# Key rows at partition 6r+i and queries picked by 24 accumulating products in an eight-core gated cross-attention kernel

## The chip, the cores and the metric

The kernel runs on the 8 NeuronCores of one Trainium2 chip. Each core computes two of the 16 sequences; layer 0 is computed for all 16 on every core, since its softmax and its quantisation mix them. The cores don't exchange data. The metric is the device time of one execution in microseconds (us), that of the slowest core.

## What is computed

Four layers, each a cross-attention into a context of 1500 tokens and a feed-forward network (FFN), both added to x through tanh gates:

```python
x = x + jnp.tanh(g_xattn[0]) * _L0_xattn_ref(_layernorm(x, axis=-1), ctx_1024, ctx_1024, ...)
x = x + jnp.tanh(g_ffn[0]) * _L0_ffn_ref(_layernorm(x, axis=-1), ...)
...
x = x + jnp.tanh(g_xattn[3]) * _L3_xattn_ref(_layernorm(x, axis=-1), ctx_1024, ctx_1024, ...)
x = x + jnp.tanh(g_ffn[3]) * _L3_ffn_ref(_layernorm(x, axis=-1), ...)
```

Sizes: 16 sequences of 56 tokens, width 128, 16 heads of 8. What matters here is the score product q k^T of layers 1 to 3. Each float32 factor is split into three bf16 parts (the value, the rest, the rest of the rest), and six products of parts are summed. `PRODUCTS = [(0, 0), (0, 1), (0, 2), (1, 0), (1, 1), (2, 0)]` lists them as (query part, key part).

## The kernel before

**Stacked rows.** TensorE contracts over partitions, so all six products are done in one matmul: for a pair of heads (a tile t, 8 of them) the keys stand in `k_rows`, 16 rows (8 numbers of 2 heads) for each product i, at partition 16i + r. That is 96 rows; layer 1 has 12 more for a position bias. The queries stand in a block matrix `qx` in the same order, made per tile.

**Laying the keys.** `lay_keys` (L1359 for layers 1 and 2, L2563 for layer 3) fills `k_rows` by DMAs from SBUF to SBUF that the sync engine (SP) issues: for each half of the heads and each product one DMA of 16 partitions x 4 tiles x 1500 keys in bf16, 187.5 KB, so 12 DMAs for a set of keys. Layers 1 and 2 have two sets each (one a sequence), layer 3 has four (two a sequence). Layer 1's sets are laid during layer 0's attention, layer 2's during layer 1's attention and FFN, layer 3's first during layer 2's FFN and its other three within layer 3's attention, where set 0 must have landed before the first scores and set 1 before the 13th of 48 chunks.

**Picking the queries.** Once the three query parts `q` are there, PE picks the rows of each tile out of them by products with 0/1 tables `k.pick` (made once by `pick_rows` on POOL in layer 0). Two products i share one output of 32 partitions: five matmuls of 32 output rows for each tile, 40 in all (L1541 to L1552 for layers 1 and 2, L2647 to L2657 for layer 3). DVE (L1592, L2692) and ACT (L1571, L2807) then copy the picked rows into `qx`, times the 0/1 column `row_head` that keeps one head of the pair.

**The order around it.** Every engine's program is written out by hand, and stages are Blocks: all engines meet at a Block's end. Layer 0's attention (`layer0_attention`) fills banks of PSUM with projected rows, works on layer 1's keys between, and then runs a loop over 16 sequences in which scores pass PE, DVE (maximum, subtraction), ACT (exponential), POOL (norm), PE (turn). Its score buffers `sc` are a ring of four. Until the loop starts, they hold layer 0's FFN weights (`W0.pack`, L537), which DVE quantises and PE turns (`turn_gate_up`, `turn_down`, L914 to L927). In layer 3 a first Block holds the query work, with POOL preparing constants beside it (L2671 to L2676), and the chunk loop is a second Block.

Of the kernel before, what the change touches and what calls it, by code (L numbers as in the profile page):

```python
# [17 lines left out]
F32 = mybir.dt.float32  # L18
BF16 = mybir.dt.bfloat16
# [65 lines left out]

# [28 lines left out]
def constants():  # L115

    p = np.arange(128)
    c = {}
    c["ident"] = np.eye(128)
    c["group_mask"] = ((p[:, None] % 32) // HD == np.arange(4)[None]).astype(np.float64)  # L120
    r = np.arange(TP)

    ph = np.zeros((128, 2, 2, 128))
    for f in range(2):
        for t in range(HT):
            for h2 in range(2):
                ph[f * HT + t, f, h2] = p // HD == 2 * t + h2
    c["pick_head"] = ph.reshape(128, -1)
    c["first_first"] = np.broadcast_to(8.0 - np.arange(8), (128, 8))
    pair = np.zeros((128, 2))  # L130
    pair[:TP] = r[:, None] // S == np.arange(2)[None]
    c["pair_mask"] = pair
    c["eps"] = np.full((128, 1), EPS)

    c["row_head"] = (p[:, None] // HD) % 2 == np.arange(2)[None]
    c["fold"] = p[:, None] % 32 == np.arange(32)[None]
    return c
# [63 lines left out]
def program(nc, d, out):  # L201

    ctx = ExitStack()
    with ctx:
# [35 lines left out]
        k.pick = sb("pick_rows", [128, 3, HT, 2, 2 * HD], BF16)  # L240
# [216 lines left out]
def layer0_attention(k, scope, P, W0, P2):  # L457
# [21 lines left out]
    sc = k.sb("scores0", [128, RING, HT, S], scope=scope)  # L479
# [36 lines left out]
    W0.take(sc[:].rearrange("p r t s -> p (r t s)"),  # L516
# [12 lines left out]
    with nc.Block() as block:  # L529
        @block.sync  # L530
        def _(sp):
# [6 lines left out]
            P.sync_loads(sp)  # L538
            P.sync_lay(sp, 0)
# [7 lines left out]
        def _(pe):  # L547
# [84 lines left out]
            def turn(b):  # L632

                pe.wait_ge(normed, b + 1)
                for a in range(2):
                    if b >= 1:
                        pe.wait_ge(p_moved, 2 * (b - 1) + a + 1)
                    for t in range(4):
                        ins = pe.transpose(ps[0:S, T_BANK + a, t * 128:(t + 1) * 128], sc[:, b % RING, 4 * a + t, :], k.ident)
                    ins.then_inc(p_turned, 1)  # L640
# [38 lines left out]
        def _(act):  # L679
# [34 lines left out]
            def exp(b):  # L714

                act.wait_ge(shifted, b + 1)
                act.activation(sc[:, b % RING], sc[:, b % RING], ACT.Exp).then_inc(exped, 1)  # L717
# [20 lines left out]
        def _(v):  # L738
# [43 lines left out]
            def shift(b):  # L782
# [7 lines left out]
                v.tensor_tensor(sc[:, b % RING], bank, top[:, b % 2, :].unsqueeze(2).to_broadcast([128, HT, S]),  # L790
                                ALU.subtract).then_inc(shifted, 1)

            def total(b):
# [4 lines left out]
                v.tensor_reduce(sums[:, b % 2, :], sc[:, b % RING], X, ALU.add).then_inc(summed, 1)  # L798
# [40 lines left out]
        def _(pool):  # L839
            def norm(b):  # L840

                pool.wait_ge(inv_done, b + 1)
                pool.tensor_tensor(sc[:, b % RING], sc[:, b % RING],  # L843
# [282 lines left out]
def attention_context(k, scope, layer):  # L1126
# [344 lines left out]
def cross_attention(k, scope, P, upcoming=None):  # L1471
# [64 lines left out]
    def queries_tensor(pe):  # L1536
# [3 lines left out]
        tile = lambda t: ps[:, Q_BANK + t // (HT // 2), t % (HT // 2) * TOK:(t % (HT // 2) + 1) * TOK]  # L1540
# [928 lines left out]
def layer3_context(k, scope):  # L2469
# [94 lines left out]
    def lay_keys(sp, n, part):  # L2564

        sp.wait_ge((rounded + rests[1:])[part], PIECES * (n + 1))
        for i in range(len(PRODUCTS)):
            if PRODUCTS[i][1] == part:
                for h in range(2):
                    sp.dma_start(kx[ROWS * i:ROWS * (i + 1), n % SETS3, h * HT // 2:(h + 1) * HT // 2, 0:KEYS],  # L2570
# [27 lines left out]
def layer3_attention(k, scope, C):  # L2598
# [40 lines left out]
    with nc.Block() as block:  # L2639
        @block.tensor  # L2640
        def _(pe):
# [5 lines left out]
            for t in range(HT):  # L2647
                both, first, second = (k.pick[:, kind, t].rearrange("p i r -> p (i r)") for kind in range(3))
                for c in range(len(PRODUCTS) // 2):
                    p0, p1 = PRODUCTS[2 * c][0], PRODUCTS[2 * c + 1][0]  # L2650
                    out = ps[4 * HD * c:4 * HD * (c + 1), Q_BANK + t // (HT // 2), t % (HT // 2) * TOK:(t % (HT // 2) + 1) * TOK]
                    if p0 == p1:
                        ins = pe.matmul(out, both, q[:, p0, :], start=True, stop=True)
                    else:
                        pe.matmul(out, first, q[:, p0, :], start=True, stop=False)
                        ins = pe.matmul(out, second, q[:, p1, :], start=False, stop=True)
            ins.then_inc(q_picked, 1)  # L2657
# [391 lines left out]
```

## Time and profile before

| | us |
|---|---|
| median of three runs (lowest, highest) | 560.48 (557.17, 560.88) |
| profiled execution: span of the slowest core, core 5 | 547.3 |
| spans of the eight cores | 532.8 to 547.3 |
| median run minus that span, what lies around it | 13.2 |
| busy on the slowest core: PE, DVE, ACT, POOL | 412.4, 393.2, 280.5, 190.7 |

The profiled execution has no time of its own beside its span; the difference to the median run stands for what lies around it. The profile is of the slowest core. Busy times are sums over stages with different limits, so what a change is worth is read from the stage where it acts. PEld is TensorE's weight load, SPq and PEq are the sequencers that issue. "idle before" with a releaser says how long the engine stood still ahead of an instruction and what ended that.

### The profile page before, as it was taken

To read this page: it belongs to the slowest core of one execution; us is meant where nothing else is said; L and a number is where in the kernel's file an instruction comes from. 1 tells how busy PE (TensorE), PEld (TensorE's weight loads), DVE (VectorE), ACT (ScalarE), POOL (GpSimd) and SP (SyncE) were. 2 spreads that over 40 slices of the span, in tenths; PEclk is the share of its full clock that TensorE was granted. 3 is DMA by queue.
4 is the path that set the end of the run, shared out by engine and by line. 5 is a ranking of instruction groups with operands and counts; after the bars stand their busy time and mean duration, and the time that the engine had idled before them with its cause. 6 is when DMAs were issued, how large, how long until landed. Compare 5 with 4: busy or idle time off the path is not lost. (4 is left out here: it accounts for less than half of the span.)

```text
span 547.3 us, 10342 instructions; the slowest of 8 cores (532.8 to 547.3 us)
## 1 busy us (share of the span) xinstructions
PE 412.4 (75%) x3911; PEld 273.4 (50%) x3911; DVE 393.2 (72%) x906; ACT 280.5 (51%) x489; POOL 190.7 (35%) x211
## 2 busy tenths in 40 slices
PE   7999999985436968965665999946358778988824
PEld 3456866653123836744652787833245335454311
DVE  2685446997748797895787868644257988999954
ACT  3445134544416876854133889643426676546611
POOL 4228122720002524400040010000456899868810
PEclk9899558997558897996775899976668999999975
DMA  8604930099000167505996000019694996680000
GB/s 228 176 2 67 122 67 2 1 121 213 1 2 1 57 89 82 149 1 183 247 182 157 2 26 1 2 30 274 78 136 97 121 112 69 82 90 3 2 0 5
DMA packets 14398, 44.84 MB, mean 82 GB/s; under 512 B 2554, under 2 KB 2794, under 8 KB 14236
## 3 DMA queue, kind: packets, MB, share of 16 engines
q1 hardware_dynamic: 14348, 44.18, 45.2%
q8 instruction: 31, 0.51, 0.5%
q14 instruction: 19, 0.16, 0.1%
HBM read 25.10 MB, written 0.06 MB: 46 GB/s over the span
## 5 line engine op out<-in xcount | busy, mean ns | idle before, releaser
L2803 ACT ACTIVATE probs<-ps 125x896 f32<-125x896 f32 x48 | 43.9, 914 | 31.9 <-PE ps L2758 31.7
L2825 DVE TENSOR_REDUCE top<-ps 125x16 f32<-125x896 f32 x48 | 52.0, 1083 | 9.0 <-PE ps L2742 8.9
L2878 POOL TENSOR_TENSOR folded<-probs 125x448 f32<-125x448 f32 x48 | 54.3, 1132 | 7.4 <-ACT probs L2803 6.2
L843 POOL TENSOR_TENSOR scores<-scores,inverse 128x448 f32<-128x448 f32 x16 | 15.7, 982 | 47.4 <-DVE inverse L800 47.3
L2758 PE MATMUL ps<-own_head,minus_top_T 128*128 128x448 bf16 x96 | 26.5, 357 | 7.6 <-ACT minus_top_T L2795 7.6
L717 ACT ACTIVATE scores<-scores 128x448 f32<-128x448 f32 x16 | 9.2, 577 | 44.1 <-DVE scores L790 44.1
L1868 DVE CUSTOM_DVE_ANT_0 parts_region<-ps,l2a_fside,l2a_row_floor 112x1000 f32<-112x1000 f32 x16 | 20.1, 1259 | 13.8 <-PE ps L1674 13.5
L2742 PEld LDWEIGHTS ps<-q_blocks,k_rows 128*128 128x128 bf16 x384 | 23.7, 99 | 12.3 <-DMA k_rows<-k_parts 3.1
L384 ACT ACT_TABLE_LOAD x16 | 20.5, 1283 | 17.9 <-PEq L1637 11.3
L2837 DVE TENSOR_REDUCE sums<-folded 125x16 f32<-125x448 f32 x48 | 29.1, 607 | 0.3 <-POOL folded L2878 0.3
L1792 ACT ACTIVATE l1a_probs_T<-ps 125x448 f32<-125x448 f32 x48 | 23.3, 546 | 11.6 <-PE ps L1689 11.5
L2742 PE MATMUL ps<-q_blocks,k_rows 128*128 128x112 bf16 x384 | 27.1, 215 | 2.5 <-DMA k_rows<-k_parts 2.5
L2772 PE MATMUL ps<-probs,v_scaled 125*32 125x224 f32 x384 | 27.7, 362 | 1.2 <-POOL v_scaled L2888 1.2
L1777 ACT ACTIVATE parts_region<-parts_region,xn_T 112x1500 f32<-112x1500 f32 x16 | 24.9, 1556 | 5.5 <-DVE xn_T L1874 5.3
L1399 POOL TENSOR_SCALAR tok_tmp<-scratch 128x500 f32<-128x500 f32 x6 | 3.6, 603 | 65.6 <-ACT scratch L1293 64.2
L1792 ACT ACTIVATE l2a_probs_T<-ps 125x448 f32<-125x448 f32 x48 | 23.1, 552 | 5.8 <-PE ps L1689 5.8
L1689 PEld LDWEIGHTS ps<-const_pack,parts_region 112*125 112x125 f32 x192 | 24.3, 196 | 2.4 <-issue 0.9
L1689 PE MATMUL ps<-const_pack,parts_region 112*125 112x112 f32 x192 | 24.4, 279 | 0.0
L371 PE MATMUL ps<-const_pack,scratch 112*128 112x112 f32 x22 | 6.1, 392 | 24.3 <-DVE scratch L339 24.3
L627 PEld LDWEIGHTS ps<-kv_rows,q_rows 8*64 8x64 f32 x512 | 20.9, 166 | 6.3 <-issue 6.3
L788 DVE TENSOR_REDUCE top<-ps 128x8 f32<-128x448 f32 x16 | 9.9, 620 | 18.5 <-PE ps L627 18.4
L627 PE MATMUL ps<-kv_rows,q_rows 8*64 8x56 f32 x512 | 23.2, 254 | 0.0
(421 smaller groups left out, 1150.6 us busy)
## 6 DMA issues: line engine op xcount, KB each, us to landing
k_rows<-parts_region SPq DMA_DIRECT2D x48, 187.5 KB, 15.5
k_rows<-k_parts SPq DMA_DIRECT2D x48, 187.5 KB, 10.1
l2a_fside<-in_fside SPq DMA_DIRECT2D x5, 656.2 KB, 16.4
experts<-in_experts SPq DMA_DIRECT2D x8, 384.0 KB, 6.6
parts_region<-in_ctxT SPq DMA_DIRECT2D x4, 750.0 KB, 10.9
l2a_fside<-in_fside SPq DMA_DIRECT2D x1, 1968.8 KB, 10.7
k_rows<-in_pack_l1a SPq DMA_DIRECT2D x2, 752.0 KB, 13.5
ctx<-in_ctxT SPq DMA_DIRECT2D x2, 750.0 KB, 7.1
```

Source lines behind the costliest of these rows:

```text
L384: act.activation(k.warmed[:, k.warms:k.warms + 1], k.c["eps"] if src is None else src, func)
L627: ins = pe.matmul(ps[HALF_ROWS * h2:HALF_ROWS * (h2 + 1), bank, t * S:(t + 1) * S], qE[r, q_at:q_at + HALF_ROWS], kv_rows[r, k_at:k_at + S ...
L1689: ins = pe.transpose(ps[0:CH, T_BANK + g, j * TP:(j + 1) * TP], lg_at(t)[:, c * CH:(c + 1) * CH], k.ident[0:TP, 0:TP])
L1777: act.activation(lg_at(t), lg_at(t), ACT.Exp, bias=neg[:, u, t:t + 1], accum_out=sums[:, u, t:t + 1]).then_inc(p_ready, 1)
L1792: act.activation(pT[:, t // 2 % 2, g * GT:(g + n) * GT, t % 2 * TP:(t % 2 + 1) * TP].rearrange("p (g j) n -> p g j n", g=n), ps[0:CH, T_BA ...
L2742: ins = pe.matmul(pair_of(m)[:, a, at * TP:(at + 1) * TP], C.kx[:, n % SETS3, t, c * CH:c * CH + 128], qx[:, b, t, :], start=(at == 0), st ...
L2758: ins = pe.matmul(heads(pair_of(m)[:, a, :]), minus_T[:, m % SLOTS_S].rearrange("p a n -> p (a n)"), own_head[:, a * HEADS // 2:(a + 1) * ...
L2772: ins = pe.matmul(ps[32 * g:32 * g + 32, O_BANK, 0:GQ], vs[:, m % RING, 32 * g:32 * g + 32], pr[:, m % RING, g * GQ:(g + 1) * GQ], start=( ...
L2803: act.activation(pr[:, m % RING, :].rearrange("p (a n) -> p a n", a=2), pair_of(m)[0:CH], ACT.Exp).then_inc(exped, 1)
L2825: v.tensor_reduce(top[:, m % FOLD_RING, :].rearrange("p (a h) -> p a h", a=2), pair_of(m)[0:CH].rearrange("p a (h q) -> p a h q", q=S), X, ...
L2837: v.tensor_reduce(sums[:, m % RING, :], folded[:, m % FOLD_RING, :].rearrange("p (h q) -> p h q", h=HEADS), X, ALU.add).then_inc(sum_done, 1)
L2878: pool.tensor_tensor(folded[:, m % FOLD_RING, :].rearrange("p (h q) -> p h q", h=HEADS), z[:, :, 0:S // 2], z[:, :, S // 2:S], ALU.add).th ...
```

## The change

1. Key row r of product i stands at partition 6r + i (`product_rows`), so each laying DMA writes to every sixth partition of 96 instead of 16 neighbouring ones. Number, size and order of the DMAs stay.
2. The query rows are picked in that order: one table of 96 columns for each part and tile, and three accumulating products of 96 output rows for each tile, 24 in all instead of 40 (`pick_queries`), in all three layers. `row_head` follows the new order. The tables grow from 768 to 2304 bf16 columns.
3. To make room, only two of layer 0's four score buffers stay in a tile of their own, the other two lie in `xn_T`. Layer 0's FFN weights are loaded into the first half of `k_rows`, and SP waits for `W0.turned` to reach 4 before it lays layer 1's first keys there.

```diff
@@ constants()
-    c["row_head"] = (p[:, None] // HD) % 2 == np.arange(2)[None]
+    c["row_head"] = p[:, None] // (len(PRODUCTS) * HD) == np.arange(2)[None]
@@ program()
-        k.pick = sb("pick_rows", [128, 3, HT, 2, 2 * HD], BF16)
+        k.pick = sb("pick_rows", [128, PARTS, HT, 2 * HD, len(PRODUCTS)], BF16)
@@ pick_rows(): after the memset of k.pick
-    for kind, block in ((0, 0), (0, 1), (1, 0), (2, 1)):
-        pool.tensor_copy(k.pick[:, kind, :, block, :].rearrange("p (h f) r -> p h f r", h=2),
-                      k.ident.rearrange("p (h r f) -> p h f r", h=2, f=HT // 2)).then_inc(k.pick_done, 1)
+    for part in range(PARTS):
+        own = [i for i, (q, _) in enumerate(PRODUCTS) if q == part]
+        for h in range(2):
+            tables = k.pick[:, part, h * HT // 2:(h + 1) * HT // 2, :, own[0]:own[-1] + 1]
+            pool.tensor_copy(tables, k.ident[:, h * 64:(h + 1) * 64].rearrange("p (r f) -> p f r", f=HT // 2).unsqueeze(
+                3).to_broadcast(tables.shape)).then_inc(k.pick_done, 1)
+def pick_queries(pe, k, q, tile):
+    for t in range(HT):
+        for part in range(PARTS):
+            ins = pe.matmul(tile(t), k.pick[:, part, t].rearrange("p r i -> p (r i)"), q[part],
+                            start=(part == 0), stop=(part == PARTS - 1))
+    return ins
+def product_rows(rows, i):
+    return rows[i:len(PRODUCTS) * 2 * HD:len(PRODUCTS)]
@@ layer0_attention()
-    sc = k.sb("scores0", [128, RING, HT, S], scope=scope)
+    sc_rows = k.sb("scores0", [128, RING // 2, HT, S], scope=scope)
+    sc_late = k.xnT[:].rearrange("p (r t s) -> p r t s", t=HT, s=S)
+    sc = [sc_rows[:, n] for n in range(RING // 2)] + [sc_late[:, n] for n in range(RING // 2)]
...
-    W0.take(sc[:].rearrange("p r t s -> p (r t s)"),
+    W0.take(k.kx[:, 0].rearrange("p t n -> p (t n)").bitcast(F32),
...
             P.sync_loads(sp)
+            sp.wait_ge(W0.turned, 4)
             P.sync_lay(sp, 0)
@@ lay_keys() of layers 1 and 2
-            sp.dma_start(kx[ROWS * i:ROWS * (i + 1), u, h * HT // 2:(h + 1) * HT // 2, :],
+            sp.dma_start(product_rows(kx, i)[:, u, h * HT // 2:(h + 1) * HT // 2, :],
                          parts[n][64 * h:64 * (h + 1), part, :]).then_inc(kx_in[n][h], 16)
@@ queries_tensor() of layers 1 and 2
-        for t in range(HT):
-            both, first, second = (k.pick[:, kind, t].rearrange("p i r -> p (i r)") for kind in range(3))
-            for c in range(len(PRODUCTS) // 2):
-                p0, p1 = PRODUCTS[2 * c][0], PRODUCTS[2 * c + 1][0]
-                out = tile(t)[2 * ROWS * c:2 * ROWS * (c + 1)]
-                if p0 == p1:
-                    ins = pe.matmul(out, both, q[p0], start=True, stop=True)
-                else:
-                    pe.matmul(out, first, q[p0], start=True, stop=False)
-                    ins = pe.matmul(out, second, q[p1], start=False, stop=True)
-        ins.then_inc(q_picked, 1)
+        pick_queries(pe, k, q, tile).then_inc(q_picked, 1)
```

Layer 3's `lay_keys` and its picking change in the same way, and every other use of `sc[:, b % RING]` becomes `sc[b % RING]`.

On PE, at the start of layer 1's attention, before (the 40 picking products, of which the first ones and the last ones are shown, are the rows that read `pick_rows`; `xn_T` holds the normed tokens turned, `l2a_fside` is the region in which layer 1's query parts lie):

```order
114 L1082 MATMUL ps<-xn_T,l2a_fside 128x56 x2
115 L1548 MATMUL ps<-l2a_fside,pick_rows 32x112
116 L1550 MATMUL ps<-l2a_fside,pick_rows 32x112
117 L1551 MATMUL ps<-l2a_fside,pick_rows 32x112
118 L1550 MATMUL ps<-l2a_fside,pick_rows 32x112
119 L1551 MATMUL ps<-l2a_fside,pick_rows 32x112
```

On PE, the same place in the changed kernel, up to the first scores (which read `k_rows`):

```order
114 L1100 MATMUL ps<-xn_T,l2a_fside 128x56 x2
115 L315 MATMUL ps<-l2a_fside,pick_rows 96x112 x24
116 L1680 MATMUL ps<-k_rows,l2a_fside 112x500 x3
117 L1295 MATMUL ps<-parts_region,l2a_pack 128x500
118 L1680 MATMUL ps<-k_rows,l2a_fside 112x500 x3
```

The 40 narrow products are now 24 wide ones; nothing else stands between the projection and the scores.

On POOL, near the start of layer 0, before (`l2a_fside` and `keys_region` are regions that layer 1's mask and keys use):

```order
8 L302 MEMSET pick_rows 128x768
9 L306 CAST pick_rows<-const_pack 128x8x16 x4
10 L1356 ISA
11 L1356 TENSOR_SCALAR l2a_fside<-l2a_fside 112x1500
12 L1343 TENSOR_TENSOR keys_region<-keys_region,parts_region 128x500 x2
```

On POOL, the same place after:

```order
8 L300 MEMSET pick_rows 128x2304
9 L307 CAST pick_rows<-const_pack 128x64x3 x2
10 L307 CAST pick_rows<-const_pack 128x64x2 x2
11 L307 CAST pick_rows<-const_pack 128x64 x2
12 L1374 ISA
13 L1374 TENSOR_SCALAR l2a_fside<-l2a_fside 112x1500
```

The memset is three times as wide and there are six casts instead of four, ahead of the mask and of POOL's share in layer 1's keys.

## Rows read from the trace of the kernel before

**Rows 1.** Spans and granted clock of the cores.
```profile
core 1: 545.3 us, clock 0.845
...
core 5: 547.3 us, clock 0.827
...
core 7: 532.8 us, clock 0.865
```

**Rows 2.** Windows, core 5 (start:end width, busy PE, PEld, DVE, ACT, POOL, PEclk, DMA share, GB/s).
```profile
50.00:110.00 60.00, 58.77 (x654) 41.26 (x654) 38.21 (x82) 21.87 (x43) 20.57 (x18) 0.72 0.41 53
162.30:164.00 1.70, 1.68 (x40) 1.44 (x40) 1.16 (x2) 0.00 (x0) 0.00 (x0) 0.50 0.03 10
255.00:258.00 3.00, 3.00 (x19) 3.00 (x18) 2.29 (x14) 0.39 (x2) 0.00 (x0) 0.62 1.03 386
390.00:405.00 15.00, 6.14 (x47) 5.02 (x48) 6.63 (x15) 3.62 (x6) 5.23 (x4) 0.50 1.06 114
411.60:412.10 0.50, 0.50 (x7) 0.49 (x6) 0.23 (x2) 0.24 (x1) 0.00 (x0) 0.50 0.00 0
```

**Rows 3.** The same stretch of layer 0 on core 7, windows.
```profile
50.00:110.00 60.00, 56.01 (x826) 39.78 (x826) 52.08 (x116) 28.60 (x56) 23.53 (x23) 1.00 0.63 83
```

**Rows 4.** Timeline, layer 1's pick: first and last products, then DVE's copies.
```profile
162.32 0.27 PE L1548 MATMUL ps<-l2a_fside,pick_rows 128*32 128x112 bf16 x1 [1.63 <-DVE l2a_fside L1583]
163.70 0.31 PE L1551 MATMUL ps<-l2a_fside,pick_rows 128*32 128x112 bf16 x2
162.30 1.17 DVE L1588 CAST l2a_fside<-l2a_fside 12x896 bf16<-12x896 f32 x2
164.06 1.27 DVE L1592 TENSOR_SCALAR l2a_fside<-ps,const_pack 96x448 bf16<-96x448 f32 x2 [0.59 <-PE ps L1551]
```

**Rows 5.** Timeline, layer 2: DVE's copies after the pick.
```profile
292.38 1.27 DVE L1592 TENSOR_SCALAR l2a_q_blocks<-ps,const_pack 96x448 bf16<-96x448 f32 x2 [0.43 <-PE ps L1551]
```

**Rows 6.** Timeline, layer 3's first Block and the start of its second, core 5.
```profile
387.52 7.45 SPq L2570 DMA_DIRECT2D k_rows<-k_parts  x12
407.78 0.69 DVE L2579 TENSOR_TENSOR v<-ps,l3a_pack 125x512 f32<-125x512 f32 x1 [0.60 <-PE ps L2536]
407.29 1.59 POOL L2676 MEMSET q_blocks<- 32x1792 bf16 x1
409.35 1.15 ACT L2807 ACTIVATE q_blocks<-ps,const_pack 96x448 bf16<-96x448 f32 x2 [7.27 <-PEq L2639]
409.96 0.57 PE L2742 MATMUL ps<-q_blocks,k_rows 128*128 128x112 bf16 x8 [2.21 <-DMA k_rows<-k_parts]
411.61 0.95 PE L2742 MATMUL ps<-q_blocks,k_rows 128*128 128x112 bf16 x8
441.63 0.57 PE L2742 MATMUL ps<-q_blocks,k_rows 128*128 128x112 bf16 x8 [0.27 <-DMA k_rows<-k_parts]
```

**Rows 7.** Timeline, layer 3: core 1's 13th chunk; core 4's start of the Block.
```profile
439.19 0.57 PE L2742 MATMUL ps<-q_blocks,k_rows 128*128 128x112 bf16 x8 [2.56 <-DMA k_rows<-k_parts]
...
401.96 1.15 ACT L2807 ACTIVATE q_blocks<-ps,const_pack 96x448 bf16<-96x448 f32 x2 [7.29 <-PEq L2639]
402.31 0.57 PE L2742 MATMUL ps<-q_blocks,k_rows 128*128 128x112 bf16 x8 [1.84 <-DMA k_rows<-k_parts]
```

**Rows 8.** Layer 3's score products by their line: ns of one, lowest/median/highest.
```profile
L2742 PE MATMUL ps<-q_blocks,k_rows x384: 212/213/301, 410.0 to 514.8; 128*128 128x112 bf16 x192
```

**Rows 9.** Timeline, layer 0: POOL's start, PE's last turn of FFN weights, SP's first lay.
```profile
4.22 0.74 POOL L302 MEMSET pick_rows<- 128x768 bf16 x1
11.28 1.52 POOL L306 CAST pick_rows<-const_pack 128x128 bf16<-128x128 f32 x4 [6.32 <-DMA const_pack<-in_pack_c]
23.59 5.28 POOL L1356 TENSOR_SCALAR l2a_fside<-l2a_fside 112x1500 f32<-112x1500 int32 x1 [10.78 <-DMA l2a_fside<-in_mask]
45.57 0.38 PE L927 MATMUL ps<-tok_tmp 128*112 128x128 f32 x2
46.94 4.60 SPq L1362 DMA_DIRECT2D k_rows<-parts_region  x6
```

More of the change, by code:

```diff
@@ L638, in turn @@
                     for t in range(4):
-                        ins = pe.transpose(ps[0:S, T_BANK + a, t * 128:(t + 1) * 128], sc[:, b % RING, 4 * a + t, :], k.ident)
+                        ins = pe.transpose(ps[0:S, T_BANK + a, t * 128:(t + 1) * 128], sc[b % RING][:, 4 * a + t, :], k.ident)
                     ins.then_inc(p_turned, 1)
@@ L716, in exp @@
                 act.wait_ge(shifted, b + 1)
-                act.activation(sc[:, b % RING], sc[:, b % RING], ACT.Exp).then_inc(exped, 1)
+                act.activation(sc[b % RING], sc[b % RING], ACT.Exp).then_inc(exped, 1)
             def move(b):
@@ L789, in shift @@
                 v.wait_ge(max_done, b + 1)
-                v.tensor_tensor(sc[:, b % RING], bank, top[:, b % 2, :].unsqueeze(2).to_broadcast([128, HT, S]),
+                v.tensor_tensor(sc[b % RING], bank, top[:, b % 2, :].unsqueeze(2).to_broadcast([128, HT, S]),
                                 ALU.subtract).then_inc(shifted, 1)
@@ L797, in total @@
                     v.wait_ge(normed, b - 1)
-                v.tensor_reduce(sums[:, b % 2, :], sc[:, b % RING], X, ALU.add).then_inc(summed, 1)
+                v.tensor_reduce(sums[:, b % 2, :], sc[b % RING], X, ALU.add).then_inc(summed, 1)
                 v.wait_ge(summed, b + 1)
@@ L842, in norm @@
                 pool.wait_ge(inv_done, b + 1)
-                pool.tensor_tensor(sc[:, b % RING], sc[:, b % RING],
+                pool.tensor_tensor(sc[b % RING], sc[b % RING],
                                    inv[:, b % 2, :].unsqueeze(2).to_broadcast([128, HT, S]), ALU.mult).then_inc(normed, 1)
@@ L1539, in queries_tensor @@
         Q.tensor(pe)
-        tile = lambda t: ps[:, Q_BANK + t // (HT // 2), t % (HT // 2) * TOK:(t % (HT // 2) + 1) * TOK]
+        tile = lambda t: ps[0:QK_ROWS, Q_BANK + t // (HT // 2), t % (HT // 2) * TOK:(t % (HT // 2) + 1) * TOK]
         pe.wait_ge(q_rest, 2)
-        for t in range(HT):
-            both, first, second = (k.pick[:, kind, t].rearrange("p i r -> p (i r)") for kind in range(3))
-            for c in range(len(PRODUCTS) // 2):
-                p0, p1 = PRODUCTS[2 * c][0], PRODUCTS[2 * c + 1][0]
-                out = tile(t)[2 * ROWS * c:2 * ROWS * (c + 1)]
-                if p0 == p1:
-                    ins = pe.matmul(out, both, q[p0], start=True, stop=True)
-                else:
-                    pe.matmul(out, first, q[p0], start=True, stop=False)
-                    ins = pe.matmul(out, second, q[p1], start=False, stop=True)
-        ins.then_inc(q_picked, 1)
+        pick_queries(pe, k, q, tile).then_inc(q_picked, 1)
         if not biased:
@@ L2569, in lay_keys @@
                 for h in range(2):
-                    sp.dma_start(kx[ROWS * i:ROWS * (i + 1), n % SETS3, h * HT // 2:(h + 1) * HT // 2, 0:KEYS],
+                    sp.dma_start(product_rows(kx, i)[:, n % SETS3, h * HT // 2:(h + 1) * HT // 2, 0:KEYS],
                                  parts[64 * h:64 * (h + 1), n % 2, part, :]).then_inc(C.kx_in[n], 16)
@@ L2646, in _ @@
             pe.wait_ge(q_split, 1)
[L2647 to L2657, printed above, removed]
+            tile = lambda t: ps[0:QROWS, Q_BANK + t // (HT // 2), t % (HT // 2) * TOK:(t % (HT // 2) + 1) * TOK]
+            pick_queries(pe, k, [q[:, i, :] for i in range(PARTS)], tile).then_inc(q_picked, 1)
             C.values(pe, 0, 2)
```

## The prediction

> **What bounds the kernel now.** I read the cores first. They share nothing, and the slowest, core 5, sets the time with 547.3 us, 2 us ahead of core 1 and 14.5 ahead of core 7 [rows 1]. Most of its lag to core 7 arises early. The windows of layer 0's attention show PE busy for 58.77 of 60 us at a granted clock of 0.72, a mix of its two levels, 1.2 and 2.4 GHz, while core 7 has 1.00 there and gets through more instructions of every engine [rows 2, 3]. So layer 0 is bound by PE and its clock, and the change adds nothing to its PE program.
>
> Next come the two places where the change touches the path. One is the pick, a serial chain at the head of layers 1 and 2: the last query part is ready, PE picks for 1.7 us, DVE copies the rows, scores start. In layer 1 DVE ends its slope copies at 163.47 and then stands idle for 0.59 us until the pick is done [rows 4]. In layer 2 DVE waits 0.43 us for it [rows 5]. So both times what ends last is the pick.
>
> The other is the laying DMAs. While they run, the DMA engines are saturated (share 1.06) and yet move only 114 GB/s; loads from HBM that fill 128 partitions reach 386 [rows 2]. A set of 12 times 187.5 KB (192,000 bytes) is 2.30 MB, 20.2 us at 114 GB/s. Among the compute engines' waits for DMAs only layer 3 waits for a lay. On core 5 PE's wait for set 0 ends at 409.96, and for set 1 it waits 0.27 us at 441.63 [rows 6]; core 1 waits 2.56 us for set 1 [rows 7].
>
> **The pick, part by part.** The 40 products start at 162.32, and the last starts at 163.70 and runs 0.31 [rows 4], at clock 0.50 throughout, that is 1.2 GHz [rows 2]. Products for different 32-row outputs run side by side, so a tile's five take two steps, and 16 steps in 1.69 - 0.31 = 1.38 us (15 gaps) are 92 ns each. After, a tile has three products that all write the same 96 rows, so nothing runs beside them: 24 steps. A wide step costs the same 92 ns: eight 128-row products in layer 3, also at clock 0.50, take 0.95 us, the last of them 0.30 [rows 2, 6, 8], and (0.95 - 0.30) / 7 = 93 ns. Accumulating costs nothing extra by these rows, as the narrow pairs L1550 and L1551 already accumulate at that pace. So each pick gets 8 x 0.093 = 0.74 us longer although it has 16 products fewer.
>
> Bounds: at the high clock such a product takes about (0.57 - 0.21) / 7 = 51 ns (first chunk of layer 3, a product alone being 213 ns, [rows 6, 8]), 24 of them 1.2 us, so at best 0.2 us less than now; were each to wait for the one before it, 24 x 0.31 = 7.4 us, 5.8 more. I take 0.74, since the nearest rows are products of that width at that clock.
>
> Layer 1: +0.74, all of it on the path. Layer 2: +0.74 likewise. Layer 3: the first Block ends when its last engine does. That is POOL's memset, at 407.29 + 1.59 = 408.88; DVE's value copy behind the pick ends at 408.47 [rows 6]. With the pick 0.74 later DVE ends at 409.21, so the Block ends 0.33 later.
>
> The Trainium skill speaks against this change here: TensorE: Matmul & The Clock Gate, Part 3 (packing small matmuls), says that products on different column tiles of the array run at once and reports 2.38 times for three of them. By that rule giving up the packing costs up to a factor over 2; by the steps above it costs 24 against 16, since the two narrow groups with pairs set the old pace.
>
> **The laying DMAs.** Each writes 16 partitions. Their number, their bytes and SP's issue time (7.45 us for 12, [rows 6]) stay, and only the target partitions are spread. No row shows such a transfer. Bounds: 114 GB/s (no effect) and 386 (the loads that reach all partitions). The skill has a rule for it. SBUF — State Buffer, Door 1, says that DMA bandwidth depends on how many of 16 ports the partitions reach: 16 neighbours reach 4 ports, about 109 GB/s, and 32 or 64 reach 8, about 218. The trace agrees with the first, 114. By that rule the spread target no longer binds but the 64 source partitions do, so a set would land in some 11 us.
>
> Without the rule I take an effect as likely from the rows alone: the engines are full while the rate is a third of what the same engines reach. How much matters little, because what there is to win is small. Set 0, core 5: its scores start 0.61 us after ACT's first copy in that Block, while on core 4 they start 0.35 after it [rows 6, 7]; so the landing costs 0.26 us beyond the Block's start. With the Block 0.33 later that nets to +0.07. Set 1: -0.27 on core 5, -2.56 on core 1. Any rate from about 130 GB/s up takes these.
>
> In layers 1 and 2 no compute engine waits for a lay (the first of layer 1 is issued at 46.94, and its scores come after 164), so faster ones give nothing. Transfers queued behind them come earlier for nobody who waits.
>
> **Layer 0.** POOL's memset grows from 0.74 to about 2.2 us (three times the columns), its casts from 1.52 to about 2.3 us by elements (768 for 512 a partition). Even with 4 us for them they end near 16, and POOL then waits for the mask until 23.59 [rows 9]: nothing, while that cover of some 8 us holds. The score ring keeps its four buffers and all waits. SP's new wait is for PE's turn of the FFN weights, which is over at 45.95; the lay starts at 46.94 after a wait for key parts [rows 9], so it costs nothing. Queued behind it are 14 DMAs for set 0, the next positions and the next context; at 114 GB/s set 0 is in by about 70, and the first to ask for it, or for its source to be free, is the key work of sequence 1, seven steps into the loop; they could be several us late at no cost.
>
> **Sum on core 5:** +0.74 + 0.74 + 0.07 - 0.27 = +1.3 us, its span 548.6. The same for core 1 is +1.5 - 2.6 and some hundredths, about -1.0, so it ends at 544 and doesn't set the time. As another core can be slowest in another execution, and most of them win more in layer 3, I take +1.0. The span lies 13.2 us under the median run, which is taken as unchanged: 560.48 + 1.0 = 561.5.
>
> **Rivals.**
> A. The change doesn't do what it says: the spread rows land no faster. For it: no row shows such a target. Against: full engines at a third of the rate. Then +0.74 + 0.74 + 0.33 = +1.8, with set 1 about as late as before: 562.3. Chance 0.12.
> B. The picks cost nothing and the lays give what cores like core 1 show: at the high clock the wide products are as quick as the old ones (-0.2 at best for each), and a slowest core with core 1's wait saves 2.6: 560.5 - 3.0 = 557.5. Against: clock 0.50 in the picks. Chance 0.09.
> C. PE keeps its high clock in layer 0's loop on the slowest core too, because everything ahead of it shifts. Cores 5 and 1 are far from core 7 already there; about half of the 14.5 us would go: 560.5 - 7 = 553.5. Against: nothing on PE moves there. Chance 0.06.
> D. Slower: strided targets make each laying DMA slower. Layer 3 has no slack for sets 0 and 1, so each us by which a set lands later is a us. A set takes 20.2 us now; from 10% more (2 us each, twice) with the picks' 1.5 it comes to 1%. At twice the time it would be +40 +1.5: 602. Against: the same bytes, descriptors and issuing. Chance 0.05.
>
> **How the numbers follow.** Forecast 0.68, and the four above. This kernel's measurement can tell about 1%, 5.6 us, from no change. Faster by more than that: C alone, 0.06. Slower: D, and a chance of 0.02 that the picks cost near their upper bound, 0.07. Within 1%: 0.87. The range: the forecast and A lie within 1 us of each other, the three runs shown spread over 3.7 us, and B reaches 557.5; the unknown of the picks and of PE's clock in the attention stages asks for a few us above. 556.5 to 566, leaving out C and D.
>
> **What would show it right.** Picks of 24 products 2.4 to 2.5 us long instead of 1.7 in each layer; DVE's wait behind them 1.2 to 1.4 us in layers 1 and 2; a lay window in layer 2's FFN at 150 to 250 GB/s instead of 114; no wait of PE for `k_rows` in layer 3; the lays of layer 0 issued where they were; POOL's casts over before 23. Wrong would be: wide products at another pace than 93 ns, a rate that stays near 114, a wait of SP for PE ahead of its first lay, or a slowest core whose clock in layer 0's loop differs from 0.7 to 0.9.

## The result and the profile after

The changed kernel took 561.2 us (median of 8 runs, 558.41 to 564.82), the kernel before 559.39 us beside it (8 runs): a ratio of 1.0052, 95% interval 1.0026 to 1.0077. In a second comparison the ratio was 1.0016 [1.0000, 1.0032]. By its slowest core, which is the metric, the change makes the kernel slower by 0.2 to 0.5%, 1 to 3 us. The second interval reaches down to no change, and there the mean over the cores is the same with and without the change (552.4 us).

The spans of the cores, each with its granted clock, of the profiled execution of the changed kernel (561.8 us in all, so 1.8 us lie around the longest span):

```profile
core 0: 546.9 us, clock 0.824
...
core 5: 560.0 us, clock 0.805
core 6: 546.8 us, clock 0.829
```

The layer 1 pick on core 5, the timeline's rows (start, us, engine, line, operation, in brackets the idle time before it and what ended it):

```profile
161.91 2.47 PE L315 MATMUL ps<-l2a_fside,pick_rows 128*96 128x112 bf16 x24 [1.63 <-DVE l2a_fside L1591]
164.42 1.27 DVE L1600 TENSOR_SCALAR l2a_fside<-ps,const_pack 96x448 bf16<-96x448 f32 x2 [1.37 <-PE ps L315]
```

Layer 2 and layer 3 likewise; in layer 3 the last rows are the first Block's last work on POOL and DVE, then the next Block's first ACT copy and first scores:

```profile
298.88 1.27 DVE L1600 TENSOR_SCALAR l2a_q_blocks<-ps,const_pack 96x448 bf16<-96x448 f32 x2 [1.21 <-PE ps L315]
...
418.24 2.48 PE L315 MATMUL ps<-q_parts,pick_rows 128*96 128x112 bf16 x24 [0.77 <-DVE q_parts L2687]
421.34 1.59 POOL L2675 MEMSET q_blocks<- 32x1792 bf16 x1
422.57 0.69 DVE L2587 TENSOR_TENSOR v<-ps,l3a_pack 125x512 f32<-125x512 f32 x1 [0.55 <-PE ps L2544]
423.56 1.15 ACT L2806 ACTIVATE q_blocks<-ps,const_pack 96x448 bf16<-96x448 f32 x2 [7.43 <-PEq L2647]
423.85 0.55 PE L2741 MATMUL ps<-q_blocks,k_rows 128*128 128x112 bf16 x8 [1.31 <-PEq L2647]
```

The reader is to compare these with [rows 4 to 6]: the pick lasts 2.47 us instead of some 1.7, and DVE stands idle for 1.37 and 1.21 us behind it instead of 0.59 and 0.43. In layer 3 DVE now ends after POOL, 423.26 against 422.93, and PE's first scores wait for the Block and no longer for `k_rows`.

Windows of core 5: the start, layer 0's loop, and two stretches in which laying DMAs run (columns as in [rows 2]):

```profile
0.00:15.00 15.00, 12.05 (x110) 6.00 (x114) 5.39 (x27) 7.29 (x8) 7.51 (x13) 0.96 0.84 242
15.00:50.00 35.00, 34.13 (x408) 19.32 (x404) 21.76 (x33) 14.80 (x20) 13.87 (x8) 0.81 0.22 56
50.00:110.00 60.00, 58.71 (x718) 40.43 (x712) 42.54 (x88) 25.73 (x50) 23.13 (x19) 0.76 0.30 67
404.00:412.00 8.00, 1.69 (x7) 1.10 (x6) 1.41 (x4) 1.49 (x2) 0.90 (x1) 0.50 1.01 239
432.00:442.00 10.00, 7.33 (x66) 5.14 (x66) 9.03 (x15) 5.45 (x12) 8.38 (x9) 1.00 1.02 254
```

At the same full share of the DMA engines the lays now move 239 and 254 GB/s, against 114 before [rows 2]. The second stretch still holds the end of a context load from HBM; in three stretches of 2 us from 436 us on, with lays alone, the rate is 239 to 242. PE waits for a lay of layer 3 nowhere, on no core. One other wait of PE on core 5, from the list of waits (us in total, times, longest), is needed below:

```profile
PE ps L2534 <- DMA ctx<-in_ctxT: 5.1, 1, 5.1
```

Layer 0's start, POOL's tables and SP's first lay, in the timeline:

```profile
4.23 2.02 POOL L300 MEMSET pick_rows<- 128x2304 bf16 x1
11.02 1.79 POOL L307 CAST pick_rows<-const_pack 128x192 bf16<-128x192 f32 x6 [4.77 <-DMA const_pack<-in_pack_c]
...
48.63 4.55 SPq L1380 DMA_DIRECT2D k_rows<-parts_region  x6
```

### The profile page after: what moved, and what is told of

It is laid out like the page before. It is cut to its first block and busy times, and to the rows that moved or that the text cites. A ratio compares the mean times of both kernels' runs of the same rounds, so it can differ in the third digit from the quotient of the medians.

```text
span 560.0 us, 10249 instructions; the slowest of 8 cores (546.8 to 560.0 us)
## 1 busy us (share of the span) xinstructions
PE 417.6 (75%) x3863; PEld 278.0 (50%) x3863; DVE 397.4 (71%) x906; ACT 280.3 (50%) x489; POOL 192.5 (34%) x213
## 5 line engine op out<-in xcount | busy, mean ns | idle before, releaser
L2877 POOL TENSOR_TENSOR folded<-probs 125x448 f32<-125x448 f32 x48 | 54.4, 1134 | 7.4 <-ACT probs L2802 6.2
L1876 DVE CUSTOM_DVE_ANT_0 parts_region<-ps,l2a_fside,l2a_row_floor 112x1000 f32<-112x1000 f32 x16 | 20.1, 1258 | 14.7 <-PE ps L1682 14.5
L1800 ACT ACTIVATE l1a_probs_T<-ps 125x448 f32<-125x448 f32 x48 | 23.5, 547 | 13.3 <-PE ps L1697 13.3
L1680 PE MATMUL ps<-k_rows,l2a_q_blocks 96*112 96x500 bf16 x48 | 21.1, 439 | 2.9 <-DVE xn_T L1876 1.5
L585 PE MATMUL ps<-l2a_fside 128*32 128x320 f32 x256 | 21.8, 487 | 1.2 <-DVE k_rows L766 0.9
L2569 POOL TENSOR_TENSOR k_rest<-k_T,k_parts 128x500 f32<-128x500 f32 x12 | 13.6, 1132 | 25.7 <-ACT k_parts L2562 25.7
L645 PEld LDWEIGHTS ps<-kv_rows,q_rows 8*64 8x64 f32 x512 | 19.2, 156 | 5.8 <-issue 5.8
L645 PE MATMUL ps<-kv_rows,q_rows 8*64 8x56 f32 x512 | 21.6, 244 | 0.0
```

Of the source, the lines that this page charges most:

```text
L585: ins = pe.matmul(ps[STRIP_ROWS * j:STRIP_ROWS * (j + 1), slot(n) + c, 0:cols], wt[:, at:at + STRIP_ROWS], src[:, j * cols:(j + 1) * cols] ...
L645: ins = pe.matmul(ps[HALF_ROWS * h2:HALF_ROWS * (h2 + 1), bank, t * S:(t + 1) * S], qE[r, q_at:q_at + HALF_ROWS], kv_rows[r, k_at:k_at + S ...
L1800: act.activation(pT[:, t // 2 % 2, g * GT:(g + n) * GT, t % 2 * TP:(t % 2 + 1) * TP].rearrange("p (g j) n -> p g j n", g=n), ps[0:CH, T_BA ...
L2877: pool.tensor_tensor(folded[:, m % FOLD_RING, :].rearrange("p (h q) -> p h q", h=HEADS), z[:, :, 0:S // 2], z[:, :, S // 2:S], ALU.add).th ...
```

## The execution shown before was a quick one

The span of the changed kernel is 12.7 us over that of [rows 1] (560.0 against 547.3), while the timed runs differ by 1 to 3 us. The windows show where the difference lies. In the execution shown ahead of the prediction layer 0's loop began near 50 us; in the changed kernel it begins at 54.4 on core 5, after 35 us at a granted clock of 0.81. Theory 1: that execution of before was unusually quick. Rival: something in the change delays the loop, by POOL's larger tables or SP's new wait. The kernel before was run once more, unchanged.

> The kernel before, unchanged, for its profile and for the noise of the comparison. Both theories: ratio 0.998 to 1.002. If the execution shown ahead of the prediction was an unusually quick one, layer 0's loop starts at 54 to 55.5 us on most cores instead of 49.5 to 51, with a granted clock near 0.81 ahead of it, and the longest span is 555 to 560 us instead of 547.3; if not, it is near 547.

Measured: ratio 0.9987 [0.9963, 1.0011]. Its windows on core 2, the slowest with 557.2 us:

```profile
0.00:15.00 15.00, 10.79 (x98) 5.35 (x102) 4.40 (x26) 6.31 (x8) 5.98 (x11) 0.98 0.83 239
15.00:50.00 35.00, 34.31 (x408) 19.32 (x404) 22.52 (x35) 15.28 (x20) 13.09 (x8) 0.81 0.22 57
```

It is the same picture as in the changed kernel: 0.81 and 408 products between 15 and 50 us. Core 5 of the execution shown before the prediction, the same window:

```profile
15.00:50.00 35.00, 33.07 (x446) 18.82 (x436) 23.74 (x35) 17.74 (x24) 15.66 (x8) 0.92 0.27 66
```

446 products at 0.92; the other seven cores of that execution had 0.92 to 1.00 there. The loop started at 54.5 us on the mean of the cores, as in the changed kernel (54.8). So the 5 us at the loop's start are no work of the change. The lead of that execution kept growing behind it: layer 1's pick began at 153.1 us on the mean of its cores, against 161.8 in before_again, and the mean span was 540.4 against 552.6. The comparisons below go by timed runs and by waits and lengths within a stage, not by that first span.

## Experiments: the parts one by one

For every kernel three things are given. The ratio is to the kernel before on the same chip. The mean span is that over the 8 cores, averaged over the timed runs, with its standard error; it is steadier than the slowest core. For before it is 552.0 ± 0.2 beside the lays alone, the moves, the wide pick and pairs; 552.4 ± 0.2 beside the changed kernel again, the filled one, the tables and before again; and 552.3 ± 0.2 beside the three of the last comparison.

**The lays alone.** Rows at 6r+i, queries picked as before; here the queries don't match their key rows, so the scores are of other products.

```
-            sp.dma_start(kx[ROWS * i:ROWS * (i + 1), u, h * HT // 2:(h + 1) * HT // 2, :],
+            sp.dma_start(product_rows(kx, i)[:, u, h * HT // 2:(h + 1) * HT // 2, :],
...
-                    sp.dma_start(kx[ROWS * i:ROWS * (i + 1), n % SETS3, h * HT // 2:(h + 1) * HT // 2, 0:KEYS],
+                    sp.dma_start(product_rows(kx, i)[:, n % SETS3, h * HT // 2:(h + 1) * HT // 2, 0:KEYS],
```

> The kernel before with the laying DMAs alone moved to partitions 6r+i; the queries are still picked in the old order, so queries and keys of the score products don't match. Theory S (the sum on record: picks +0.74 us each, spread lays win in layer 3 only, moves cost nothing): no PE wait for k_rows in layer 3, 1 to 3 us faster than before, ratio 0.995 to 0.998; lay windows at 150 to 250 GB/s. Rival L (what the change costs comes from the lays): ratio 1.00 or above.

Measured: 0.9959 [0.9936, 0.9982], mean span 549.2 ± 0.4. The lays give 2.3 to 2.8 us. PE waits for a lay of layer 3 on no core, as expected. I had counted 0.3 for core 5 and 2.6 for a core like core 1.

**Layer 0's moves alone** (the score ring in two places, the FFN weights in `kx`, SP's wait).

> The kernel before with layer 0's moves alone (two of four score buffers in xn_T, FFN weights in k_rows, SP's wait for their turn). Theory S: nothing, ratio 0.999 to 1.001. Rival M (the moves cost in layer 0): ratio 1.003 to 1.006 and a loop of layer 0 that starts or ends some us later on the cores with the same clock.

Measured: 0.9998 [0.9972, 1.0024], mean span 552.2 ± 0.4: nothing, as predicted.

**The wide pick alone**, with the moves that make room for its tables, in the old layout.

```
-            for c in range(len(PRODUCTS) // 2):
...
+        for part in range(PARTS):
+            ins = pe.matmul(tile(t), k.pick[:, part, t].rearrange("p i r -> p (i r)"), q[part],
+                            start=(part == 0), stop=(part == PARTS - 1))
```

> Layer 0's moves and 24 wide accumulating picks with tables of 2304 columns, but rows and lays in the old order 16i+r. Theory S: picks of 2.4 us for 1.7, +1.5 us in layers 1 and 2 and up to +0.33 in layer 3, ratio about 1.003, and the old waits for k_rows stay. Rival C (the clock in layer 0 falls because of what stands at its start): ratio 1.005 or more and a granted clock of 0.86 instead of 0.94 to 1.00 in the first 50 us on every core.

Measured: 1.0066 [1.0036, 1.0096], mean span 554.9 ± 0.4. That is 2.9 to 3.7 us, where the longer picks explain 1.5 to 1.8. From the start of the first pick product to that of the first score, by the timeline, layer 1 takes 3.1 us on every core of before and 3.88 to 3.89 in the changed kernel, layer 2 3.14 and 3.92. So each pick costs 0.8 us, as worked out, and something else costs 1 to 2 us. Of rival C the ratio came (1.005 or more) and the cause didn't: the granted clock between 15 and 50 us is 0.81 on every core here, and just so in before_again and with the moves alone. The large tables are in this kernel too, so a part of the 1 to 2 us can be theirs; what they cost is measured further down.

**Both at once, in another way.** Rows at 32(i // 2) + 2r + i % 2: two products interleaved in each 32 partitions, so that the 40 narrow picks stay (their tables with r and i swapped) and a lay still reaches twice as many partitions.

```
+def product_rows(rows, i):
+    at = 4 * HD * (i // 2) + i % 2
+    return rows[at:at + 4 * HD - 1:2]
...
-    c["row_head"] = (p[:, None] // HD) % 2 == np.arange(2)[None]
+    c["row_head"] = (p[:, None] // (2 * HD)) % 2 == np.arange(2)[None]
```

> Key rows at partition 32(i div 2) + 2r + (i mod 2): the two products of a pair interleaved in their 32 rows. The 40 narrow picks, their tables' size and layer 0 stay as before. Theory S: lays faster than 114 GB/s (the skill's port rule would give 8 ports and the same 200 or so GB/s as with 6r+i, since the sources reach 8), picks 1.7 us as before, no moves: 1 to 3 us faster than before, ratio 0.995 to 0.998. Rival L: as before or slower.

Measured: 0.9973 [0.9951, 0.9995], mean span 549.7 ± 0.5; a second time, on another chip (label pairs_again), 0.9983 [0.9971, 0.9995].

> The pairs kernel once more, beside the others of this call: ratio 0.995 to 0.999, context landing as in the first run of it (8 to 10 us, 13 where another core loads at the same time), PE's wait 2.6 us on the mean.

So spread lays with narrow picks beat both kernels, if by little.

## What else the wide pick costs

Among PE's waits for DMAs in the layers' middle, one differs between the kernels with narrow and with wide picks, and it has nothing to do with queries: that for the first context of layer 3, which SP issues at the start of layer 2's FFN. Mean over the 8 cores of one profile each:

| kernel | PE's wait for `ctx`, us | issue to landing, us (lowest to highest) |
| --- | --- | --- |
| before, the execution shown ahead | 2.9 | 10.5 (8.8 to 13.0) |
| before_again | 3.7 | 11.7 (9.3 to 13.7) |
| moves only | 2.9 | 10.9 (8.0 to 14.2) |
| lays only | 2.4 | 10.4 (8.0 to 15.3) |
| pairs, pairs again | 2.6, 2.8 | 10.5, 10.9 (8.2 to 13.3) |
| wide pick | 4.8 | 13.2 (10.9 to 15.6) |
| changed kernel | 4.8 | 12.7 (11.0 to 15.5) |
| changed kernel again | 5.2 | 13.2 (10.8 to 15.0) |

In the wide ones no core falls below 10.8 us. The means of single profiles mix two things, though, which are taken apart under "The neighbouring core" below. The DMA view of core 5 of the changed kernel's second run, over 9 us from just before that issue (queue, kind: packets, MB, share; then the issues with their median us to landing), is:

```profile
q1 hardware_dynamic: 572, 3.03, 97.4%
q8 instruction: 1, 0.02, 0.7%
issues: line engine op xcount, KB each, median us to landing
k_rows<-in_pack_l1a SPq DMA_DIRECT2D x2, 752.0 KB, 14.5
l3a_pack<-in_pack_l3a SPq DMA_DIRECT2D x1, 898.0 KB, 6.6
ctx<-in_ctxT SPq DMA_DIRECT2D x1, 750.0 KB, 10.8
```

There is a packet of another kind in it: one piece of program. The page counts, for the whole span of before,

```profile
PE 412.4 (75%) x3911; PEld 273.4 (50%) x3911; DVE 393.2 (72%) x906; ACT 280.5 (51%) x489; POOL 190.7 (35%) x211
q8 instruction: 31, 0.51, 0.5%
```

**The program filled up again.** The changed kernel with 16 small products ahead of the pick in layers 1 and 2, in PE's wait for the query's last part; the pick overwrites what they wrote.

```
+def fill_program(pe, k, tile):
+    for n in range(2 * HT):
+        pe.matmul(tile(n // 2)[:, 0:2 * HD], k.pick[:, 0, 0].rearrange("p r i -> p (r i)"),
+                  k.pick[:, 1, 0].rearrange("p r i -> p (r i)")[:, 0:2 * HD], start=True, stop=True)
...
+        fill_program(pe, k, tile)
         pe.wait_ge(q_rest, 2)
```

> The changed kernel with 16 small products (16 columns each, on zeros and ones of the pick tables, overwritten by the pick) issued by PE while it waits for the query's last part, ahead of the pick in layers 1 and 2: PE's program gets back the 2 x 32 instructions that the change took out, and nothing else changes. Theory 1 (PE's next 16 KB piece of program is loaded 64 instructions later in the work than before, and so in the middle of the third layer's context load, whose last packets it delays): the program load falls ahead of that context load again, its landing is 8 to 10 us where no other core loads at the same time, PE's wait for it is 2.5 to 3 us on the mean, and the kernel is 1.5 to 2.5 us faster than the changed one, ratio to before 0.999 to 1.003. Rival (the larger pick tables move the context tile and the key rows to other addresses): landing 11 to 15 us and wait 4.8 us as in the changed kernel, time the same as its or up to 0.5 us longer.

> The changed kernel once more, beside the three others of this call. Both theories: ratio to the kernel before 1.003 to 1.007, and from the issue of the third layer's first context load in layer 2 to its landing 11 to 15 us (8 to 10 in most cores of the kernels with narrow picks), PE's wait for it 4.8 us on the mean of the cores. The mean over the cores of the span is 0 to 1 us above before's on the same chip.

Measured: filled 0.9963 [0.9935, 0.9991], the changed kernel beside it 1.0016 [1.0000, 1.0032]; mean spans 549.7 ± 0.3 and 552.4 ± 0.2. So 32 added products make it 2.7 to 3.0 us quicker. That is more than I had expected (1.5 to 2.5, a ratio of 0.999 to 1.003), and the changed kernel beside it fell short of its 1.003 to 1.007. Core 3 of the filled kernel, the same view from just before the issue, then PE's wait:

```profile
q1 hardware_dynamic: 584, 3.07, 99.0%
issues: line engine op xcount, KB each, median us to landing
k_rows<-in_pack_l1a SPq DMA_DIRECT2D x2, 752.0 KB, 13.0
l3a_pack<-in_pack_l3a SPq DMA_DIRECT2D x1, 898.0 KB, 6.3
ctx<-in_ctxT SPq DMA_DIRECT2D x1, 750.0 KB, 8.2
...
PE ps L2542 <- DMA ctx<-in_ctxT: 1.2, 1, 1.2
```

The pack ahead of the context lands within 0.3 us as in the row above; the q8 row is gone, and the context lands 2.6 us earlier; both cores are ones whose neighbour issued the same load 6 us or more before or after them. Over the cores it takes 9.0 us (8.1 to 10.1) instead of 13.2, with the piece 3.6 to 8.0 us ahead of the issue again, PE waits 1.6 us instead of 5.2, and layer 2's FFN up to layer 3's first score takes 38.7 us instead of 41.8. This is below the kernels with narrow picks too, and so more than the piece's return explains (see "The neighbouring core"). The timeline of core 1 shows that the fill itself costs nothing, as DVE's last step still ends PE's wait:

```profile
162.39 1.42 PE L323 MATMUL ps<-pick_rows 128*96 128x16 bf16 x16
164.22 2.48 PE L315 MATMUL ps<-l2a_fside,pick_rows 128*96 128x112 bf16 x24 [0.41 <-DVE l2a_fside L1599]
```

A second time, on another chip, it came out less clear, 0.9983 [0.9958, 1.0009], with mean span 550.8 ± 0.3 (before 552.3); its waits for the context were again 1.6 us.

> The filled version of the changed kernel once more, beside pairs: ratio 0.994 to 0.999. Theory 1: as quick as pairs within 1 us, since its picks cost 1.5 us more and its context lands some tenths to 1 us earlier. Rival (the first result was luck of the comparison): ratio 1.000 to 1.002.

Its mean span, 550.8, is within 1 us of that of pairs again, 550.6, as Theory 1 had it; the interval of the ratio alone would still let the rival in.

**The tables alone:** before with the moves, a table of the new size and 8 casts on POOL, narrow picks from its first third.

> The kernel before with layer 0's moves and with a pick table of the changed kernel's size (POOL's memset over 2304 columns, 8 casts), of which the 40 narrow products read the first third; old layout and old lays. Theory 1 (program load): context landing 8 to 10 us where no other core loads at the same time, PE's wait 2.4 to 2.9 us on the mean, ratio to before 0.998 to 1.002. Rival (addresses): landing 11 us and more, wait 4.8, ratio 1.003 to 1.006. A third theory, that POOL's longer start costs something: the loop of layer 0 starts later than 55.5 us.

Measured: 1.0024 [0.9996, 1.0051], mean span 553.4 ± 0.3, 0.9 us over before. PE's wait for the context is 3.6 us and the landing 11.7 (9.6 to 14.7), the same as in before_again; both numbers lie between those that I gave to the two theories, as before's own do there. Since before_again has the old addresses, the addresses are not what delays the context. But the tables have a price of their own, 0.9 us with a standard error of 0.3 (the ratio, 1.0024, lies between the two theories' ranges); the loop of layer 0 started at 55.2 us on the mean, so it isn't the third theory's. 0.3 us of it stand at the start of layer 1's first Block, where DVE waits longer for the switch of Blocks, here and in the changed kernel but not with the wide pick alone. On core 3 of the changed kernel, and of the moves-only kernel:

```profile
156.88 0.29 DVE L346 BATCH_NORM_STATS2 ln_bn_stats<-x_tok 112x6 f32<-112x128 f32 x1 [1.15 <-PEq L276]
```
```profile
155.17 0.29 DVE L331 BATCH_NORM_STATS2 ln_bn_stats<-x_tok 112x6 f32<-112x128 f32 x1 [0.80 <-PEq L278]
```

What sets these 0.35 us was not tried, and where the rest of the tables' price stands isn't known.

**The mirror.** Pairs, whose program is as long as before's, with 48 small products added in each of layers 1 and 2 where PE waits anyway. 192 instructions more put the pieces where the changed kernel has them. The added products are of the same kind (here `fill_program` takes their number and writes 32 rows).

```
+        fill_program(pe, k, tile, 32)
         norm_tensor(pe, k, TILES, 0)
         Q.tensor(pe)
+        fill_program(pe, k, tile, 16)
         pe.wait_ge(q_rest, 2)
```

> The pairs kernel (narrow picks, PE's program as long as before's) with 48 small products added in layer 1 and 48 in layer 2, where PE waits for DVE anyway (32 ahead of the normalised tokens, 16 ahead of the query's last part; one took 75 to 90 ns, the waits are 3.4 and 1.6 us). That is 192 instructions of PE more by layer 2's FFN, so that its 16 KB pieces of program, some 256 instructions each, end there 64 instructions later in the work than in pairs, as they do in the changed kernel. Theory 1 (program load beside the third layer's context load): landing 11 to 15 us instead of 8 to 10 (13 where another core loads at the same time), PE's wait for it 4.5 to 5.5 us on the mean instead of 2.6, and 1.5 to 3 us slower than pairs, ratio to before 0.999 to 1.003, though no instruction of the path was added. Rival (after_filled was quicker for another reason, as PE kept busier ahead of the pick): no slower than pairs, or quicker by up to 2 us.

Measured: the piece is back in the window, on every core 5.6 to 9.4 us behind the issue, and so is the delay. Core 3, over 9 us from just before the issue, and its wait; then that wait in pairs again, same core:

```profile
q8 instruction: 1, 0.02, 0.6%
...
l3a_pack<-in_pack_l3a SPq DMA_DIRECT2D x1, 898.0 KB, 6.6
ctx<-in_ctxT SPq DMA_DIRECT2D x1, 750.0 KB, 11.3
...
PE ps L2542 <- DMA ctx<-in_ctxT: 4.2, 1, 4.2
```
```profile
PE ps L2533 <- DMA ctx<-in_ctxT: 1.4, 1, 1.4
```

Over the cores the landing is 12.6 us (10.2 to 14.3) against 10.9, PE's wait 4.5 against 2.8, and the stage up to layer 3's first score 41.5 ± 0.4 against 39.9 ± 0.5. In the time it shows only weakly: mean span 551.5 ± 0.5 against 550.6 ± 0.3, and the ratios are both 0.9983. So the effect on the wait is shown both ways, that on the time clearly in one comparison (2.7 us) and at about 1 us in the other (0.9, with a standard error of 0.6), which is under what I expected.

**The neighbouring core.** How long the context takes hangs on a second thing as well. All 13 profiles, 104 cores, grouped by whether the piece falls into the load and by when the neighbour (cores 0 and 1, 2 and 3, 4 and 5, 6 and 7) issued the same load, each by its own time from the start; from issue to landing in us, with the number of cores:

| the neighbour issued it | piece ahead of the load | piece within the load |
| --- | --- | --- |
| 6 us or more before or after | 9.1 (22 cores) | 11.3 (4) |
| less than 6 us after | 9.6 (25) | 11.9 (14) |
| less than 6 us before | 12.9 (25) | 14.4 (14) |

In each row the load takes 1.5 to 2.3 us longer with the piece in it; by a fit of both effects together it is 2.0 us, with a standard error of 0.2. A core whose neighbour was just ahead of it pays 3.6 us. So the piece's delay isn't the neighbour's, but its size was overstated by the filled kernel: there 14 of the 16 cores of its two profiles stand in the first row, against 12 of 88 in all the others. Why they do isn't known; in the timed runs the two cores of a pair end as far apart in it (7.1 and 6.6 us on the mean) as in others (4.9 to 7.8).

## Why the prediction was right in its number and wrong in its parts

The forecast, 561.5 us and no change that can be told, held. Its sum held by luck, because two errors met: the lays gave 2 to 2.5 us more than was counted, and the wide pick cost 1.4 to 2.2 us more.

- **Picks in layers 1 and 2: +0.74 each.** Right for the picks themselves. 24 products took 2.47 us, (2.47 - 0.30) / 23 = 94 ns a step against the 93 taken from other wide products, and the way from pick to score grew by 0.8 us. The Trainium skill's rule (TensorE: Matmul & The Clock Gate, Part 3) that packing pays a factor over 2 was not what this pick lost; it lost 24 against 16 steps, a factor 1.5.
- **Layer 3: the Block ends 0.33 later.** DVE passes POOL by exactly that, 423.26 against 422.93. ACT's first copy starts 0.30 us after the last engine instead of 0.47 [rows 6], so 0.16 is left of it. From the pick's start to layer 3's first score the changed kernel takes 5.5 to 5.6 us, before 5.5 to 5.8, so the longer pick shows nowhere there. What stands ahead of the pick was not in the working at all: the context.
- **The rate of the lays: no row shows such a transfer, bounds 114 and 386.** Measured some 240 GB/s. The Trainium skill's rule (SBUF — State Buffer, Door 1) gave the direction and the order of size: 16 neighbours reach about 109, where the trace had 114; its 218 for 64 source partitions is under what was measured, and the measurement decides. In layer 3 the DMAs of the two halves of the heads take turns, so with several in flight the reads reach all 128 partitions, and the working's bound by 64 of them needn't hold.
- **What faster lays are worth: -0.27 on core 5, -2.56 on core 1.** Mis-sized. Alone they gave 2.3 to 2.8 us. I had read one core of one quick execution; on the mean of 8 cores layer 3's score stage, by the timeline from the first score's start to the last's, takes 105.5 us in that same profile, 104.2 with the lays alone and 103.0 in the changed kernel. DVE's idle time ahead of the maxima falls with it, from 8.9 us to 5.3 with the lays alone and 3.6 in the changed kernel. About 1.3 of the lays' gain stand there; the remaining 1 to 1.5 us could not be placed, as single profiles of the other stages scatter by more. The step from 104.2 to 103.0 isn't the lays': the wide pick with the old lays has 104.2 as well, 1.3 less than before, so the wide pick shortens this stage. The cause stays open.
- **"So each pick gets 8 x 0.093 = 0.74 us longer although it has 16 products fewer": no term for what the shorter program moves.** This is the step that failed. In layer 2's FFN PE waits for a transfer, the first context of layer 3 (for 1.6 us on core 5 already in the trace that the prediction was made from), and that lands 2.0 us later when a piece of PE's program is loaded within it. The pick's own count, 16 products fewer, puts the piece there. Nor was this wait in the working ("only layer 3 waits for a lay" is right, but the context isn't a lay). Wide picks, with their tables, cost 1 to 2 us more than the picks.
- **The cores "share nothing".** They share no data; but a core whose neighbour issued the same load less than 6 us before it got it 3.6 us later.
- **"The span lies 13.2 us under the median run, which is taken as unchanged."** Wrong: 1.8 us lie around a span. The other 11 were a quick execution; some 5 of them arose in its first 50 us, at the higher granted clock, and the rest behind.
- **Layer 0: nothing.** Right: moves alone 0.9998. POOL's memset took 2.02 us and its casts 1.79, over long before the mask came at 22.49, and the lays were issued at 48.63, at once when the key parts were there.

Rival A (lays no faster) and D (slower) are excluded by the windows, B's free picks by the 2.47 us (its other half, 2.6 us from the lays, came about), and C's high clock in the loop by the granted 0.76.

The balance as measured, part by part, is: lays -2.3 to -2.8, moves 0, wide pick with its tables +2.9 to +3.7, together +0.1 to +1.4 us. Within the wide pick's share stand the picks with 1.6, the late context with up to 2.0, the tables with up to 0.9, and against them the 1.3 us of layer 3's score stage; how these add up wasn't separated, nor is the Block switch of 0.3, which the changed kernel has and the wide pick alone hasn't, in it. The changed kernel was measured at 0.0 us (standard error 0.3) in the mean span (552.4 beside 552.4) and at +0.9 and +2.9 us by the ratios, which follow the slowest core.

## What to carry to other kernels

When products are cut out of a long unrolled program, everything behind them moves against the points at which the next piece of program is loaded. If a load on the critical path is in flight there, and the DMA engines are full, look for a row of another queue in that window, with and without the edit, before the edit itself is blamed. Compare cores whose neighbours load alike: here a neighbour just ahead cost more than the piece. A layout that spreads partitions in pairs had most of the faster transfers' gain without giving up the packed products: before a change pays for one thing with another, look for the layout between the two.

And one profile is one execution: hold its span against the timed runs, and where they differ by more than a microsecond or two, read stage lengths and waits over all cores.

## What was not expected of the hardware

- One 16 KB piece of program, beside a 750 KB context load with all DMA engines busy, goes with a landing 2.0 us later over all profiles (2.6 in the rows above, 10.8 against 8.2 us), though the piece is 0.7% of the traffic time in that window. How the 16 engines share it out was not tried apart.
- 32 added products of 75 to 90 ns in a wait made a kernel 2.7 us quicker in one comparison.
- Of two neighbouring cores that load the same 750 KB less than 6 us apart, the later one has it after 12.9 us, the earlier one after 9.6.
- The granted clock between 15 and 50 us was 0.81 on nearly all cores of all profiles taken later, and 0.92 to 1.00 on the cores of the first one. Layer 0's loop started at 53.7 to 55.7 us instead of 49.3 to 51.0. What decides it was not found; on cores 6 and 7 of the pairs kernel's first profile it started at 51.3 and 49.0.
